# Message stages of a graph network: more buffers, weights from another queue, earlier row loads

### Which function is being tuned?

```python
def _gine_layer(x, src, dst, edge_attr, eps, We, be, W1, b1, gamma, beta, W2, b2):
    e = edge_attr @ We + be
    m = jax.nn.relu(x[src] + e)
    agg = jax.ops.segment_sum(m, dst, num_segments=x.shape[0])
    h = ((1.0 + eps) * x + agg) @ W1 + b1
    ...
    return jax.nn.relu(h @ W2 + b2)
...
x = x + _L1_gnn_ref(_layernorm(x, axis=-1), ...)
```

### What does the change do?

Result buffers go from four to ten, gather buffers from eight to ten, and the pairs of high and low parts from four to six. The weight load moves from SyncE's queue to ScalarE's, behind the landing of the third gather (in the normalising stage 12 tiles on), and its split is made in four pieces, one per tile. Border rows are issued ahead of the result store, and the last product waits for the border rows alone. The node rows for the next stage are loaded behind the store of tile 22 (34 in the normalising stage) rather than behind the last store. In the normalising stage the root of the variance and the shift are computed for batches of up to four tiles.

```diff
--- before.py
+++ after.py
@@ -1853,6 +1853,10 @@
 MESSAGE_PIECES = MESSAGE_CHUNKS + 2
 
 
+MESSAGE_BATCHES = [range(a, b) for a, b in zip([0, 1, 2] + list(range(4, ET, 4)), [1, 2] + list(range(4, ET, 4)) + [ET])]
+BATCH_OF = {t: b for b, tiles in enumerate(MESSAGE_BATCHES) for t in tiles}
+
+
 def message_phase(core, ed, table, layer, weight, ident, half, normal, kept, ahead):
 
 
@@ -1860,34 +1864,39 @@
 
 
     nc = core.nc
-    W, R, XR = 4, 8, 4
+    W, R, XR, Q = 6, 10, 4, 10
     CHUNK = 5
     HEAD = XR * P
-    SPLIT_AT = ET // 2
+    LOOK = 3
+    SPLIT_AT, ROWS_AT = 24 if normal else 6, 34 if normal else 22
+    batches = MESSAGE_BATCHES
+    of = lambda b: slice(batches[b].start, batches[b].stop)
+    closes = lambda t: t + 1 == ET or BATCH_OF[t + 1] != BATCH_OF[t]
     summed = lambda t: normal or t % 2 == 0
     of_pe = lambda t: sum(summed(k) for k in range(t + 1))
     of_dve = lambda t: max(0, t + 1) - of_pe(t)
-    names = ("w whi wlo terms more sel0 sel1 sel2 sel3 sel4 sel5 sel6 sel7 E X z mh ml B res zero H hres done st0 st1 st2 st3 "
-             "bn aggr var rstd nb nx xin swg0 swg1 swg2 swg3 swg4 swg5 swg6 swg7")
+    names = ("w whi wlo terms more sel0 sel1 sel2 sel3 sel4 sel5 sel6 sel7 E X z mh ml B res zero H hres done edge tail st0 st1 st2 st3 st4 st5 st6 st7 st8 st9 "
+             "bn aggr var rstd nb nx xin swg0 swg1 swg2 swg3 swg4 swg5 swg6 swg7 swg8 swg9")
     with core.phase("message", names) as (s, sbuf, psum):
         split = Split(s, *weight)
         raw = weight[0]
         select, edge_terms, attr_terms = kept
         sbuf("select", [P, ET, P], F32R)
-        x = [sbuf(f"x{q}", [P, D]) for q in range(R)]
+        x = [sbuf(f"x{q}", [P, D]) for q in range(MESSAGE_ROWS - 2)]
         z = [sbuf(f"z{q}", [P, D]) for q in range(2)]
         sbuf("edge_terms", [TERMS, EP], F32R), sbuf("attr_terms", [TERMS, D], F32R)
         borders = sbuf("borders", [EDGE_ROWS, D])
         mh = [sbuf(f"mh{q}", [P, D], F32R) for q in range(W)]
         ml = [sbuf(f"ml{q}", [P, D], F32R) for q in range(W)]
-        res = [sbuf(f"res{q}", [P, D]) for q in range(W)]
+        res = [sbuf(f"res{q}", [P, D]) for q in range(Q)]
         hres = sbuf("hres", [ET, D])
+        x += [sbuf(f"x{q}", [P, D]) for q in range(MESSAGE_ROWS - 2, R)]
         bn, mv = sbuf("bn", [P, ET, 6]), sbuf("mv", [P, ET, 2])
         rs, nb = sbuf("rs", [P, ET]), sbuf("nb", [P, ET])
         X = [psum(f"X{q}", [P, D]) for q in range(XR)]
         B = [psum(f"B{q}", [P, D]) for q in range(3)]
         H = psum("H", [ET, D])
-        ga, st = [s[f"swg{q}"] for q in range(R)], [s[f"st{q}"] for q in range(W)]
+        ga, st = [s[f"swg{q}"] for q in range(R)], [s[f"st{q}"] for q in range(Q)]
         sum_of = lambda t: X[t % XR] if summed(t) else z[t // 2 % 2]
 
         def wait_sum(eng, t):
@@ -1910,17 +1919,18 @@
                 eng.wait_ge(s["zero"], 1)
 
                 def store(t):
-                    if t == 2:
-                        split.load(eng)
+                    main, border = (st[t % Q], st[t % Q]) if t < ET - Q else (s["tail"], s["edge"])
                     eng.wait_ge(s["res"], t + 1)
-                    eng.dma_start(ed.sums[1][t * P:(t + 1) * P, :], res[t % W][:, :]).then_inc(st[t % W], 16)
-                    eng.dma_start(borders[t:LAST + t + 1:LAST, :], res[t % W][0:P:P - 1, :]).then_inc(st[t % W], 16)
+                    eng.dma_start(borders[t:LAST + t + 1:LAST, :], res[t % Q][0:P:P - 1, :]).then_inc(border, 16)
+                    eng.dma_start(ed.sums[1][t * P:(t + 1) * P, :], res[t % Q][:, :]).then_inc(main, 16)
+                    if t == ROWS_AT:
+                        eng.wait_ge(s["wlo"], KC)
+                        for g in range(2):
+                            eng.dma_start(raw[:, g * TILES:(g + 1) * TILES, :], rows(table, g, False)).then_inc(s["xin"], 16)
                 static_pipeline([(0, store)], ET)
-                eng.wait_ge(s["wlo"], 1)
-                for g in range(2):
-                    eng.dma_start(raw[:, g * TILES:(g + 1) * TILES, :], rows(table, g, False)).then_inc(s["xin"], 16)
                 eng.wait_ge(s["hres"], 1)
                 eng.dma_start(ed.sums[1][EP:EP + ET, :], hres[:, :]).then_inc(s["done"], 16)
+                eng.wait_ge(s["tail"], 16 * Q)
                 eng.wait_ge(s["xin"], 32)
                 eng.wait_ge(s["done"], 16)
 
@@ -1933,9 +1943,11 @@
                                            bass.IndirectOffsetOnAxis(ap=ed.partner[1][:, t:t + 1], axis=0)).then_inc(ga[t % R], 16)
 
                 def rstd(t):
-                    eng.wait_ge(s["var"], t + 1)
-                    eng.tensor_tensor(rs[:, t:t + 1], mv[:, t, 1:2], half[:, 0:1], ALU.pow).then_inc(s["rstd"], 1)
-                static_pipeline([(0, gather)] + ([(3, rstd)] if normal else []), ET)
+                    if closes(t):
+                        b = BATCH_OF[t]
+                        eng.wait_ge(s["var"], b + 1)
+                        eng.tensor_tensor(rs[:, of(b)], mv[:, of(b), 1], half[:, 0:len(batches[b])], ALU.pow).then_inc(s["rstd"], 1)
+                static_pipeline([(0, gather)] + ([(LOOK, rstd)] if normal else []), ET)
 
             @block.vector
             def _(eng):
@@ -1944,12 +1956,16 @@
                     eng.bn_stats(bn[:, t, :], x[t % R][:, :]).then_inc(s["bn"], 1)
                     eng.wait_ge(s["bn"], t + 1)
                     eng.bn_aggr(mv[:, t, :], bn[:, t, :]).then_inc(s["aggr"], 1)
-                    eng.wait_ge(s["aggr"], t + 1)
-                    eng.tensor_scalar(mv[:, t, 1:2], mv[:, t, 1:2], EPS, None, ALU.add).then_inc(s["var"], 1)
+                    if closes(t):
+                        b = BATCH_OF[t]
+                        eng.wait_ge(s["aggr"], t + 1)
+                        eng.tensor_scalar(mv[:, of(b), 1], mv[:, of(b), 1], EPS, None, ALU.add).then_inc(s["var"], 1)
 
                 def shift(t):
-                    eng.wait_ge(s["rstd"], t + 1)
-                    eng.scalar_tensor_tensor(nb[:, t:t + 1], mv[:, t, 0:1], -1.0, rs[:, t:t + 1], ALU.mult, ALU.mult).then_inc(s["nb"], 1)
+                    if closes(t):
+                        b = BATCH_OF[t]
+                        eng.wait_ge(s["rstd"], b + 1)
+                        eng.scalar_tensor_tensor(nb[:, of(b)], mv[:, of(b), 0], -1.0, rs[:, of(b)], ALU.mult, ALU.mult).then_inc(s["nb"], 1)
 
                 def add(t):
                     if summed(t):
@@ -1968,11 +1984,12 @@
                 eng.memset(borders[:, :], 0.0).then_inc(s["zero"], 1)
 
                 def weight_low(t):
-                    if t == SPLIT_AT + W:
-                        split.low(eng)
+                    c = t - SPLIT_AT - 2
+                    if 0 <= c < KC:
+                        eng.wait_ge(s["whi"], c + 1)
+                        eng.tensor_tensor(weight[3][:, c, :], raw[:, c, :], weight[2][:, c, :].bitcast(F32), ALU.subtract).then_inc(s["wlo"], 1)
                 if normal:
-                    static_pipeline([(0, stats), (1, shift), (3, low)], ET)
-                    split.low(eng)
+                    static_pipeline([(0, stats), (1, shift), (6, low), (6, weight_low)], ET)
                 else:
                     static_pipeline([(0, add), (1, low), (1, weight_low)], ET)
                 eng.wait_ge(s["H"], 1)
@@ -1981,7 +1998,7 @@
             @block.scalar
             def _(eng):
                 def norm(t):
-                    eng.wait_ge(s["nb"], t + 1)
+                    eng.wait_ge(s["nb"], BATCH_OF[t] + 1)
                     eng.activation(x[t % R][:, :], x[t % R][:, :], ACT.Identity, bias=nb[:, t:t + 1], scale=rs[:, t:t + 1]).then_inc(s["nx"], 1)
 
                 def high(t):
@@ -1991,17 +2008,23 @@
 
                 def result(t):
                     eng.wait_ge(s["B"], t + 1)
-                    wait(eng, st[t % W], t // W * 32)
-                    eng.activation(res[t % W][:, :], B[t % 3][:, :], ACT.Copy).then_inc(s["res"], 1)
+                    wait(eng, st[t % Q], t // Q * 32)
+                    eng.activation(res[t % Q][:, :], B[t % 3][:, :], ACT.Copy).then_inc(s["res"], 1)
 
                 def weight_high(t):
-                    if t == SPLIT_AT:
-                        split.high(eng)
+                    c = t - SPLIT_AT
+                    if 0 <= c < KC:
+                        eng.wait_ge(s["w"], 16)
+                        eng.activation(weight[2][:, c, :], raw[:, c, :], ACT.Copy).then_inc(s["whi"], 1)
+
+                def fetch(t):
+                    if t == 0:
+                        eng.wait_ge(ga[2], 16)
+                        split.load(eng)
                 if normal:
-                    static_pipeline([(0, norm), (1, high), (4, result)], ET)
-                    split.high(eng)
+                    static_pipeline([(0, norm), (1, high), (4, result), (2, weight_high), (SPLIT_AT - 12, fetch)], ET)
                 else:
```

(5 more changed lines are left out.)

### What did one profiled run look like?

How to read it: one execution, slowest core, us unless ns; L and a number is a source line. 1 busy time by engine, 2 the same in 40 slices (tenths; PEclk the granted TensorE clock), 3 DMA queues, 4 the chain that set the end, 5 groups by cost and what they waited for, 6 DMA issues and landing times. The chain is left out here.

```text
span 4540.8 us, 65002 instructions
## 1 busy us (share of the span) xinstructions
PE 4084.8 (90%) x22630; PEld 3319.3 (73%) x22630; DVE 2802.7 (62%) x5418; ACT 2085.5 (46%) x3584; POOL 1497.0 (33%) x1431
## 2 busy tenths in 40 slices
PE   7888999889977968789999999998899998999967
PEld 3447788777766656549988589886699874998844
DVE  5665666569965677568844445443555435557888
ACT  1222233333357334265567533575434764335566
POOL 1442266228820758654400333102332004330010
PEclk9998999999988578799999999998999998999965
DMA  8985488449964879765423655225653237545677
GB/s 308 402 330 178 159 293 267 174 142 376 390 229 146 316 151 178 158 220 158 155 74 116 219 167 158 93 104 164 206 158 113 94 123 238 163 146 145 185 198 211
DMA packets 460260, 886.20 MB, mean 195 GB/s; under 512 B 70660, under 2 KB 111221, under 8 KB 459182
## 3 DMA queue, kind: packets, MB, share of 16 engines
q1 hardware_dynamic: 293498, 524.25, 33.9%
q0 software_dynamic: 90016, 237.51, 18.9%
q10 hardware_dynamic: 76456, 120.69, 7.6%
HBM read 609.61 MB, written 303.62 MB: 201 GB/s over the span
## 5 line engine op out<-in xcount | busy, mean ns | idle before, releaser
L2087 POOL DMA_INDIRECT hidden_agg<-edge_sums,edge_where x316 | 354.1, 1121 | 700.5 <-DVE layer_raw_inner L2174 288.5
L1932 POOL DMA_INDIRECT message_x<-g,edge_partner x120 | 118.1, 984 | 771.3 <-POOLq L150 458.2
L783 PE MATMUL hidden_O<-hidden_xh,layer_hi_inner 128*128 128x256 f32 (+1 forms) x1280 | 368.5, 288 | 0.0
L785 PE MATMUL hidden_O<-hidden_xl,layer_hi_inner 128*128 128x256 f32 (+1 forms) x1280 | 362.3, 283 | 0.0
L784 PE MATMUL hidden_O<-hidden_xh,layer_lo_inner 128*128 128x256 f32 (+1 forms) x1280 | 361.6, 283 | 0.0
L2131 ACT ACTIVATE hT_inner<-hidden_O,hidden_b 128x256 f32<-128x256 f32 (+1 forms) x320 | 124.1, 471 | 335.6 <-PE hidden_O L785 335.6
L783 PE MATMUL root_O<-root_hi,root_xh 128*128 128x512 f32 (+1 forms) x632 | 254.1, 402 | 10.6 <-DVE root_xl L1183 10.6
L783 PE MATMUL output_O<-layer_hi_inner,output_hh 128*128 128x512 f32 (+1 forms) x632 | 250.0, 396 | 1.0 <-DVE output_hl L2268 1.0
L784 PE MATMUL output_O<-layer_hi_inner,output_hl 128*128 128x512 f32 (+1 forms) x632 | 249.6, 395 | 0.0
L785 PE MATMUL output_O<-layer_lo_inner,output_hh 128*128 128x512 f32 (+1 forms) x632 | 249.6, 395 | 0.0
L2277 DVE TENSOR_TENSOR layer_raw_inner<-output_O,output_b2t 128x1024 f32<-128x1024 f32 x80 | 96.9, 1211 | 243.2 <-PE output_O L785 243.2
(11 more groups left out here) (505 smaller groups left out, 12681.0 us busy)
## 6 DMA issues: line engine op xcount, KB each, us to landing
edge_sums<-message_res SPq DMA_DIRECT2D x160, 256.0 KB
layer_raw_inner<-g SPq DMA_DIRECT2D x78, 512.0 KB, 4.1
g<-layer_raw_inner SPq DMA_DIRECT2D x78, 512.0 KB
room<-in_L_gnn_basis SPq DMA_DIRECT2D x30, 1280.0 KB, 13.6
order_basis<-in_L_gnn_basis SPq DMA_DIRECT2D x18, 1280.0 KB, 14.3
edge_sums<-relation_res SPq DMA_DIRECT2D x82, 256.0 KB
order_x<-in_x SPq DMA_DIRECT2D x39, 512.0 KB
normed<-order_y ACTq DMA_DIRECT2D x39, 512.0 KB
```

What stands on the lines that cost most here:

```text
L783: eng.matmul(out, a_hi, b_hi, start=start, stop=False)
L785: return eng.matmul(out, a_hi, b_lo, start=False, stop=stop)
L1932: eng.indirect_dma_start(x[t % R][:, :], None, table, bass.IndirectOffsetOnAxis(ap=ed.partner[1][:, t:t + 1], axis=0)).then_inc(ga[t % R], 16)
L2087: eng.indirect_dma_start(agg[j % R][0:n, :], None, ed.sums[1], bass.IndirectOffsetOnAxis(ap=ed.where[1][0:n, c:c + 1], axis=0)).then_inc(g ...
```

### What were the times without the change?

| | |
|---|---|
| median of three runs | 4557.2 us (4544.28 to 4563.69) |
| profiled execution | 4542.55 us, span 4540.8 us |
| granted TensorE clock, mean | 0.912 |
| busy: TensorE, VectorE, ScalarE, GpSimd | 90%, 62%, 46%, 33% of the span |
| message stages | first result copy to last: 1928.5 to 2001.1, 2548.1 to 2612.3, 3148.4 to 3216.8, 3749.4 to 3818.5 us |
| ScalarE's result copies waiting for border writes | 25.4 us in 17 waits, none in the first stage |
| issue of one border write, of one result store | 0.50 us, 0.32 us |

### Did it help?

Faster: a run takes 0.71% less time than it did.

The changed kernel takes 4517.96 us in the median of five runs (4502.3 to 4529.34), beside 4554.72 us before (4544.28 to 4563.69, now five runs): a ratio of 0.9929, 95% interval 0.9908 to 0.9949, so 0.7% faster. The profiled executions have spans of 4540.8 and 4500.5 us. The three plain stages (those without row normalisation) account for nearly all of the 40.3 us between them.

The account below looks back on a forecast made before the run. The prediction took result copies waiting for border writes as the plain stages' stall: 14 us returned there, 2 us from tails, 1 to 2 us from the normalising stage, 17 to 18 us in sum, giving 4539 us (4517 to 4557).

Parts of the forecast that it names:

- main step: Three plain stages: result copies wait for border writes, 7.65 us in the final stage, with four buffers; ten remove the wait.
- The failed step: Three plain stages: 39 intervals should take 59.3 us each, the excess is 23.8 us in all, and 60%, 14 us, returns.
- the split in pieces: Plain stages: the weight split made in pieces removes the later jolt; no size of its own given.
- The discount: Plain stages: DMA already 0.98 busy at 343 GB/s, so weights and moved node rows cost about 3 us each somewhere.
- The tails: End of each of four message stages: border rows issued first save about 0.5 us each, 2 us in all.
- The normalising stage: ScalarE busy 18.4 of 20 us, not relieved by batching; 1 to 2 us gained, from the earlier row load.
- The strongest way to the other side: Message stages: DMA backlog only shifts, ScalarE starts late, batches starve it; 3 to 5 us more per stage, about 4572 us.

### Why was the prediction right in its main step, and too small?

The prediction gave 4539 us (4517 to 4557) with 0.37 for faster by over 0.5%; measured were 4517.96 us and 0.7%, inside the range by one microsecond, which is luck: the outcome it held likelier, a change within 0.5% (0.57), did not come. Its mechanism held and its size was half, 17 to 18 us against 37.

**The cause.** The plain message stages, the three without row normalisation, were slowed by a stall, in which ScalarE's result copies waited for their buffers' writes to land, 25.4 us in all. The change took away that wait. The kernel before issued the 1 MB weight load on SyncE's queue between the stores. In the final stage the load was issued at 3752.20 us; the border write of tile 2, issued at 3753.36, released its buffer only for the copy at 3766.79, 13 us later.

```profile
3752.20 0.40 SPq L765 DMA_DIRECT2D layer_raw_final<-in_L_gnn_W  x1
...
3753.36 0.51 SPq L1917 DMA_DIRECT2D message_borders<-message_res  x1
```

Four buffers at 1.5 us a tile cover about 6 us. The copies, then TensorE, then the gathers stopped: in 3761 to 3771 us TensorE was busy 3.47 of 10 us at a clock of 0.58, between its two levels. A stall cost more than its wait: in the second plain stage the copies waited 5.2 us and the stage took 12.0 us more than its floor, for TensorE, idle behind the wait, ran at a granted clock of 0.50 from 3163 to 3178 us, with up to 3.06 us from copy to copy instead of 1.5 on the mean. The Trainium skill, "DMA: Bandwidth & Descriptors", section "Queues, rings and completion order", states that each DMA engine consumes its ring's descriptors in order and that a completion increment lands only after all earlier writes of that engine, across its queues; the 13 us agree with a small write held up behind a big load, though no run here looked inside an engine. By that rule a load on another queue would hold the write up as well, so it doesn't say whether the load's queue or its time counted.

Ten result buffers alone took the kernel to 4519.54 us, with no wait left: the writes may land late, nobody needs the buffer. The weight load of the plain stages on ScalarE's queue, at the stage's start, alone took it to 4518.28 us, with four buffers. Either part takes away most of the same stall. With all the change but four buffers the kernel took 4551.81 us (ratio 1.001, 0.9996 to 1.0025). Within the whole change the ten buffers are therefore what its gain stands on. Other parts of it (the store issued second, the rows loaded in mid-stage) make four buffers worse: with both undone the four-buffer form took 4526.44 us (ratio 0.9963, 0.9943 to 0.9983), some 21 us less by the ratios.

**The failed step: the size of the excess and the share that returns.** The prediction took 39 x 1.52 = 59.3 us as the stage without a stall, an excess of 23.8 us, and let 60% of it, 14 us, return. The last three copies of a stage follow one another in 0.55 us, so the floor is 36 x 1.52 + 3 x 0.55 = 56.4 us and the excess 7.8 + 12.0 + 12.7 = 32.5 us. And all of it returned: 32.7 us. Ten result buffers alone gave 24.6 us of that. In the trace of that run the whole split of the weights still breaks the pace, and in one stage TensorE's clock fell to 0.66 behind it, so the split in pieces, which the prediction named as a help, fits the other 8.1 us; no run had it alone. The discount was for DMA traffic: a DMA share of 0.98 at 343 GB/s was taken for a full DMA. The changed kernel moved 379 GB/s in mid-stage, with TensorE busy 15.00 of 15 us, and with ten buffers alone the kernel moved 412, with TensorE busy 10.00 of 10:

```profile
3746.00:3756.00 10.00, 10.00 (x28) 4.44 (x27) 6.57 (x11) 7.48 (x14) 6.56 (x7) 1.00 1.05 412
```

A share near 1 was not a limit on bytes; TensorE's pace was the limit there, and the weights and rows cost the stages no time that can be seen. The Trainium skill, "DMA: Bandwidth & Descriptors", section "Specifications", gives 435 GB/s as the fabric's ceiling, and about 358 as a core's limit at HBM; the measured 379 and 412 GB/s keep to the first and exceed the second. The same page of the Trainium skill states in its section "Issuing engines are not separate DMA queues" that DMAs of all issuing engines run on the same 16 DMA engines, and that issuing from several saves only issue time. The move of the weights, with the same bytes, gained 29 us, so this case shows a gain of another kind: the load no longer stood among the stores in SyncE's queue, and it also came earlier. The two weren't separated.

**The tails.** Predicted were 0.5 us for each of four stages, 2 us in all. From the last copy to the next stage's first load the plain stages took 10.1, 10.1 and 10.0 us before, 9.8, 9.7 and 9.4 after, 1.3 us less; the normalising one 11.8 and 10.6. That is 2.5 us, with the earlier row load in it. The size held; that the order of the two issues made it was not shown alone.

**The normalising stage.** Predicted were 1 to 2 us less, measured 1.1 us more. The prediction took ScalarE, busy 18.4 of 20 us, as the limit that batching doesn't touch; in that same window TensorE was busy 20.00 of 20 us, and it still was after the change, so mid-stage had little to give. The start of the stage became worse: from the clearing of the border rows to the first result copy it took 17.7 us before and 20.8 after. In the new order the batches of roots hold back the third tile and the low part runs six tiles behind the statistics, so TensorE idles at the start, and its clock falls. It waited 2.15 us in the changed kernel, and 2.82 us in the changed kernel with four result buffers:

```profile
1929.19 2.07 PE L2047 MATMUL message_X<-message_x,cst_ident 128*128 128x512 f32 x2 [2.15 <-ACT message_x L2002]
...
1924.39 1.28 PE L2047 MATMUL message_X<-message_x,cst_ident 128*128 128x512 f32 x2 [2.82 <-ACT message_x L2002]
```

In the twenty microseconds from 1925 us on the granted clock was 1.00 before, 0.91 after the change, and 0.51 in the changed kernel with four result buffers, with the same code in this place but for that ring:

```profile
1925.00:1945.00 20.00, 18.59 (x49) 8.10 (x47) 16.40 (x51) 16.43 (x28) 15.42 (x21) 1.00 0.84 271
...
1925.00:1945.00 20.00, 17.85 (x43) 7.53 (x42) 15.92 (x40) 14.35 (x24) 15.39 (x16) 0.91 0.79 250
...
1925.00:1945.00 20.00, 19.85 (x30) 7.95 (x28) 10.87 (x27) 9.98 (x17) 9.88 (x11) 0.51 0.57 170
```

From the first to the last copy this stage took 72.6, 72.3 and 74.2 us in three kernels with the old form (the one before, ten buffers alone, the weight load alone), and 71.8, 85.0, 77.6, 72.2 and 81.1 us in five with the new lag (4.9 us of the 85.0 are waits for stores). Batches are not the only reason: computed tile by tile, with the new lag kept, the stage took the 81.1 us, and there TensorE waited 3.89 us for the first low part. In the four kernels with batches TensorE's wait ended with the normalised rows. So the lag of six and the batches each fit the rows of their runs; a run with the lag alone undone wasn't made, and the split between them stays open.

**The strongest way to the other side**, that early weights, rows in mid-stage and batches would cost 3 to 5 us a stage, came true only as this loss, and as the loss of everything with four buffers. ScalarE did not start late behind the third gather: the plain stages' first copies came sooner, as the account shows.

**The account.** From the clearing of the border rows to the next stage's first load the plain stages took 86.3, 91.5 and 91.8 us before, 77.7, 76.2 and 78.0 after, 37.7 us less. Of these, 32.7 lie between the first and the last copy, 1.3 behind the last, and 3.7 ahead of the first (12.0, 13.0 and 12.7 us before, 11.6, 10.6 and 11.8 after), for which the prediction had no term. The normalising stage took 1.1 us more; the rest of the profiled span is 3.7 us less, outside the stages that were changed.

### What carries over to other kernels?

A ring of output buffers has to cover the time from the copy to the landing at its worst, not at its median: look for a big load issued among the stores, and give the ring that many tiles or move the load ahead. A stall is paid twice where TensorE idles behind it, in the wait and in the lower clock after it. When two cures of one stall are on hand, try each alone, since their gains don't add. Take the floor of a stage from its whole pattern, fill and drain included, and don't take a DMA share near 1 for a full DMA while the compute engines are what sets the pace.

### What did the runs show of the hardware?

The DMA share stood at 0.98 with 343 GB/s in the kernel before and at 1.05 with 412 GB/s with ten result buffers alone: the share doesn't tell how many more bytes the engines could carry. And a short idle stretch of TensorE can be followed by a half-clock stretch of very different length. At the start of the normalising stage, with four result buffers, a wait of 2.82 us was followed by a granted clock of 0.50 until 1948 us, more than 20 us, with a pair of products in 2.08 us instead of 1.13; in the changed kernel a wait of 2.15 us was followed by half clock for about 3 us; and with the shorter rings in the plain stages a wait of 1.65 us by half clock for about 16. The length of the wait didn't order them.
